# A graph network's edge stage: filter products in four row groups, half of the vector messages summed by TensorE, loop written out

## What was changed

- The filter products of the two tiles use four groups of 32 rows of `soft` (now 128 x 128 instead of 64 x 256) and `w_2` (each half loaded twice), and go to four PSUM banks: `f_ps` has two banks. PE issues all four in a row, and ACT takes them out behind one wait. `turn_ps` and `hid_ps` share one bank, `tail_ps`.
- The attributes are turned by an ordinary product with the identity, straight from the records, so POOL's copy `attr` goes. The hidden numbers of attributes come from one product with a block-diagonal `w_f1` (two blocks of 32), those of scalars from two products of 128 columns per weight.
- POOL gathers straight from `far_node`: the index copies (L1426) and the wait behind each go.
- Half of the vector messages: of the six (tile, component) pairs DVE keeps three; for the other three ACT scales `firsts` into extra slots of the message buffer, and PE adds those slots, and the scalar part of `firsts`, in two further products of 384 and 256 columns with the same one-hot weights. DVE's last add (L1669) goes. The second message buffer is a new tile of 8 slots.
- The one-hot matrix of `add_up` is made by two `tensor_scalar` instead of one `tensor_tensor`.
- The loop is written out for all 75 supertiles with constant addresses and counts; the lags reach 7 instead of 5, and the order of the stages on each engine is new.
- `interaction_nodes` issues 20 loads on SP instead of 17; the two of `w_f1` stand last, behind a memset of POOL. DVE and PE wait for all of them.

```diff
-LAGS = 5
+LAGS = 7
+def staged(stages):
+    for u in range(S + LAGS):
         for lag, stage in stages:
+            if 0 <= u - lag < S:
+                stage(u - lag)
...
+            sp.wait_ge(f1_cleared, 1)
+            for k in range(TPS):
+                sp.dma_start(c.w_f1[k * HID:k * HID + HID, k * HID:k * HID + HID], c.ins["L2_gnn_W_f1"]) \
+                    .then_inc(loaded, 16)
...
-        all_loaded = 16 * 17
+        all_loaded = 16 * 20
...
+    BY_ACT = ((0, 1), (0,))
+    SLOTS = 8
+    ADDED, RAW = 4, 7
...
-            staged(pool, [(0, gather), (1, take_fixed), (1, add_inner), (3, thirds)])
+            staged([(5, thirds), (0, gather), (2, take_q), (2, add_inner)])
...
+            def filters(u):
+                pe.wait_ge(soft_shifted, u + 1)
+                freed(pe, weights_ready, u, 1)
+                for n, to in ((0, f_ps[:, 0, :]), (1, f_ps[:, 1, :]), (2, s_ps[:, 0, :]), (3, s_ps[:, 1, :])):
+                    rows = slice(n * HID, n * HID + HID)
+                    last = nc.tensor.matmul(to, soft[rows, u % 2, :], c.w_2[rows, :], start=True, stop=True)
+                last.then_inc(filtered, 1)
...
+                nc.tensor.matmul(sum_ps[:], hot[:, u % 2, 0, :], of[:, 0, 0:FB, :], start=True, stop=False)
                 for k in range(TPS):
+                    n = 1 + len(BY_ACT[k])
+                    nc.tensor.matmul(sum_ps[:, 0:n * MUL], hot[:, u % 2, k, :], of[:, k, ADDED:ADDED + n, :],
+                                     start=False, stop=False)
+                nc.tensor.matmul(sum_ps[:], hot[:, u % 2, 1, :], of[:, 1, 0:FB, :], start=False, stop=True) \
+                    .then_inc(sums_ready, 1)
-            staged(pe, [(1, gather_near), (5, add_up), (2, turn_inner), (3, filters), (2, hidden)])
+            staged([(4, filters), (3, turn), (2, gather_near), (3, hidden), (6, add_up)])
...
-            staged(act, [(3, scale_vectors), (2, take_turned), (3, take_filter), (2, take_hidden)])
+            staged([(4, take_filter), (3, take_turned), (4, scale_vectors), (3, take_hidden), (5, scale_firsts)])
...
-            staged(dve, [(3, shift), (1, product), (0, one_hot_turned), (4, messages), (5, take_sums), (4, one_hot),
-                         (3, weigh)])
+            staged([(4, shift), (6, block_of), (7, take_sums), (5, messages), (1, one_hot_turned), (2, product),
+                    (5, one_hot), (4, weigh)])
```

More of the change, by code:

```diff
@@ L1361, in interaction_edges, with freed @@
     nc = c.nc
[L1362 to L1372, removed]
+    (hot_t_ready, near_ready, prod_ready, ip_ready, turned, turned_out, hid_ready, soft_step, soft_shifted, filtered,
+     filter_out, weights_ready, dots_ready, thirds_ready, firsts_ready, vectors_ready, step, msgs_ready, hot_ready,
+     sums_ready, sums_added, sums_cleared, index_made, q_ready) = (semaphore(c, "edge_" + n) for n in (
+         "onehots_turned", "near", "products", "inner", "turned", "turned_out", "hidden", "softplus_step", "shifted",
+         "filtered", "filter_out", "weights", "dots", "thirds", "firsts", "vectors", "step", "messages", "onehots",
+         "sums", "added", "sums_cleared", "indices_made", "near_scalars"))
     arrived = c.gathered
     places_arrived = [semaphore(c, f"places_arrived_{g}") for g in range(3)]
-    STEPS = 3
+    BY_ACT = ((0, 1), (0,))
+    BY_DVE = tuple(tuple(m for m in range(3) if m not in taken) for taken in BY_ACT)
+    SLOTS = 8
+    ADDED, RAW = 4, 7
+    def freed(engine, signal, u, ring, per=1):
+        if u >= ring:
+            engine.wait_ge(signal, (u - ring + 1) * per)
     with ExitStack() as stack, nc.Block() as block:
@@ L1465, in _, with gather_near @@
             pool.wait_ge(index_made, 1)
-            staged(pool, [(0, gather), (1, take_fixed), (1, add_inner), (3, thirds)])
+            staged([(5, thirds), (0, gather), (2, take_q), (2, add_inner)])
         @block.tensor
         def _(pe):
[L1470 to L1478, removed]
+            def gather_near(u):
+                block_of = pe.value_load(c.block_reg[0:1, u:u + 1], min_val=0, max_val=NB - 1)
+                pe.wait_ge(hot_t_ready, u + 1)
+                freed(pe, prod_ready, u, 1)
@@ L1489, in turn_inner @@
                 for k in range(TPS):
[L1490 removed]
+                    nc.tensor.transpose(inner_ps[:, k * P:k * P + P], inner[:, u % 2, k, :], c.ident[:])
                 for k in range(TPS):
[L1492 removed]
+                    last = nc.tensor.matmul(attr_ps[k * HID:k * HID + HID, :], c.recs[:, u * TPS + k, 0:HID],
+                                            c.ident[:], start=True, stop=True)
@@ new lines, in hidden @@
+                to = [hid_ps[(TPS + k) * HID:(TPS + k + 1) * HID, :] for k in range(TPS)]
+                for k in range(TPS):
+                    nc.tensor.matmul(to[k], c.w_s1[:, 2, :], inner_t[:, k * P:k * P + P], start=True, stop=False)
+                for k in range(TPS):
+                    last = nc.tensor.matmul(to[k], q[:, u % 2, :], hot_t[:, u % 3, k * P:k * P + P], start=False,
+                                            stop=True)
+                last.then_inc(hid_ready, 1)
+            def filters(u):
[5 more added lines that the diff above has]
+                last.then_inc(filtered, 1)
@@ new lines, in one_hot, with product @@
+            def one_hot(u):
+                freed(dve, sums_ready, u, 2)
+                for k in range(TPS):
+                    t = u * TPS + k
+                    last = nc.vector.tensor_scalar(hot[:, u % 2, k, :], c.iota_tile[:, 0:P], c.i_local[:, t:t + 1], None,
+                                                   ALU.is_equal)
+                last.then_inc(hot_ready, 1)
+            def product(u):
+                dve.wait_ge(near_ready, u + 1)
+                for k in range(TPS):
+                    dve.wait_ge(arrived[(u * TPS + k) % (UNROLL * TPS)], u // UNROLL * 16 + 16)
+                to = far[:, u % UNROLL, :, 0:3 * MUL]
+                nc.vector.tensor_tensor(to, near_ps[:, :, 0:3 * MUL], to, ALU.mult).then_inc(prod_ready, 1)
@@ L1637, in weigh, with shift @@
+            def shift(u):
+                dve.wait_ge(soft_step, u * 3 + 3)
+                nc.vector.scalar_tensor_tensor(soft[:, u % 2, :], hid_ps, 0.0, soft[:, u % 2, :], ALU.max, ALU.add) \
+                    .then_inc(soft_shifted, 1)
+            def weigh(u):
+                b = u % 2
+                dve.wait_ge(filter_out, (u + 1) * 2 * TPS)
+                dve.wait_ge(filtered, u + 1)
                 nc.vector.tensor_tensor(weight[:, b, :, :, :],
@@ L1657, in messages @@
+                dve.wait_ge(dots_ready, u + 1)
+                nc.vector.tensor_tensor(scaled(0), scaled(0), scaled(1), ALU.add).then_inc(step, 1)
+                dve.wait_ge(step, u * 2 + 1)
+                nc.vector.tensor_tensor(scaled(0), scaled(0), scaled(2), ALU.add).then_inc(step, 1)
+                dve.wait_ge(thirds_ready, u + 1)
+                dve.wait_ge(firsts_ready, u + 1)
                 for k in range(TPS):
-                    for m in range(3):
+                    for m in BY_DVE[k]:
+                        at = R_SH + 1 + m
@@ L1659, in messages @@
                         nc.vector.scalar_tensor_tensor(
-                            msg[:, b, k, 1 + m, :], firsts[:, k, 1, :],
-                            c.recs[:, bass.ds(u * TPS + k, 1), R_SH + 1 + m], msg[:, b, k, 1 + m, :], ALU.mult,
-                            ALU.add)
-                if not (isinstance(u, int) and u == 0):
-                    blocks.append(block_of(u - 1))
-                dve.wait_ge(step, u * STEPS + 3)
-                nc.vector.tensor_tensor(dot[:], dot[:], weight[:, b, :, 3, :], ALU.mult).then_inc(fourth_ready, 1)
@@ L1668, in messages @@
-                dve.wait_ge(fourth_ready, u + 1)
-                last = nc.vector.tensor_tensor(msg[:, b, :, 0, :], firsts[:, :, 0, :], dot[:], ALU.add)
-                last.then_inc(msgs_ready, 1)
-                dve.wait_ge(msgs_ready, made("messages", u))
-            def take_sums(u, r, turn):
-                block = blocks.pop() if blocks else block_of(u)
-                dve.wait_ge(sums_ready, made("sums", u))
-                dve.wait_ge(sums_added, free("added", u, 1))
+                            of[:, k, 1 + m, :], of[:, k, RAW, :], c.recs[:, u * TPS + k, at:at + 1], of[:, k, 1 + m, :],
@@ L1677, in take_sums @@
+                            ALU.mult, ALU.add)
+                dve.wait_ge(step, u * 2 + 2)
+                nc.vector.tensor_tensor(of[:, :, 0, :], scaled(0), weight[:, u % 2, :, 3, :], ALU.mult) \
+                    .then_inc(msgs_ready, 1)
+            def take_sums(u):
+                block = block_of(u)
+                dve.wait_ge(sums_ready, u + 1)
+                freed(dve, sums_added, u, 1)
                 to = c.sums[:, bass.ds(block, 1), :, :]
```

290 lines of the change are left out of this document (113 added, 177 removed).

## What the kernel has to compute

```
p1   = x1 @ W_pre1                          # 3 components of 128 per node
inner = sum_m p1[i, m] * p1[j, m] / 3       # 128 numbers per edge
w = (ssp(edge_attr_32 @ W_f1) @ W_f2) * (ssp([p0[i], p0[i], inner] @ W_s1) @ W_s2)
w = 4 filters of 128 numbers;  sh = edge_attr_4 (1 + 3 numbers)
scalar message  = w0*sh0*x0[j] + w3*sum_m x1[j, m]*sh[1+m] / sqrt(3)
vector message m = w1*x0[j]*sh[1+m] + w2*sh0*x1[j, m]
out[i] = sum of the messages of the edges that end in i
```

## Where the time went without the edit

| | |
|---|---|
| Median of 3 runs | 1738.77 us (1738.32 to 1747.2) |
| Profiled execution, its own time | 1742.29 us |
| Span of its trace | 1740.3 us |
| PE, DVE, ACT, POOL busy over the span | 89%, 72%, 43%, 44% |
| Mean granted TensorE clock | 0.898 of 2.4 GHz |
| Edge stage in the trace | 870 to 1586 us |

### One profiled run, no edit

How to read it: one execution, slowest core, us unless ns; L and a number is a source line. 1 busy time by engine, 2 the same in 40 slices (tenths; PEclk the granted TensorE clock), 3 DMA queues, 4 the chain that set the end, 5 groups by cost and what they waited for, 6 DMA issues and landing times. The chain is left out here.

```text
span 1740.3 us, 23387 instructions
## 1 busy us (share of the span) xinstructions
PE 1550.7 (89%) x5721; PEld 851.1 (49%) x5722; DVE 1244.4 (72%) x2250; ACT 756.7 (43%) x1764; POOL 762.1 (44%) x969
## 2 busy tenths in 40 slices
PE   5599999999977698985769999999999999995898
PEld 3255686444454698983523333333333333333343
DVE  8975798312249799893648998888899898987123
ACT  2254454000011788782135655555555555552010
POOL 0000797377306630000057777677676676750000
PEclk9799999999978698797869999899899899987899
DMA  8991000000010350001244443333333334420101
GB/s 215 51 181 45 1 2 1 7 16 16 7 43 0 110 77 1 1 1 31 85 130 122 121 121 112 105 120 120 99 119 121 101 116 121 120 64 1 55 6 42
DMA packets 96771, 122.03 MB, mean 70 GB/s; under 512 B 49835, under 2 KB 78145, under 8 KB 96705
## 3 DMA queue, kind: packets, MB, share of 16 engines
q1 hardware_dynamic: 80353, 49.65, 16.2%
q0 software_dynamic: 16352, 71.55, 13.2%
HBM read 100.80 MB, written 11.59 MB: 65 GB/s over the span
## 5 line engine op out<-in xcount | busy, mean ns | idle before, releaser
L1430 POOL DMA_INDIRECT far<-far_rows,far_index x150 | 173.3, 1155 | 121.2 <-POOL far_index L1426 112.4
L432 POOL TENSOR_SCALAR hot_i<-iota_row,il 128x128 f32<-128x128 bf16 x125 | 108.5, 885 | 179.6 <-DVE il L454 171.8
L1513 PE MATMUL f_ps<-w,soft 32*128 32x512 f32 x300 | 169.1, 643 | 9.6 <-ACT pair L1576 0.4
L613 POOL DMA_INDIRECT records<-recs,place_i x136 | 136.9, 1006 | 87.6 <-issue 40.8
L1461 POOL TENSOR_TENSOR pair<-far,pair 128x768 f32<-128x768 f32 x75 | 136.3, 1817 | 86.7 <-DVE pair L1637 86.7
L1530 PE MATMUL sum_ps<-pair,hot 128*128 128x512 f32 x300 | 159.7, 659 | 10.4 <-DVE hot L1613 10.0
L1480 PE MATMUL near_ps<-table,hot_t 128*128 x300 | 142.5, 606 | 15.9 <-DVE hot_t L1607 15.9
L1041 PE MATMUL sum_ps<-wx,prob_t 128*128 128x65 f32 x1024 | 138.8, 295 | 14.5 <-DVE prob_t L1073 14.5
L1517 PE MATMUL s_ps<-w,soft 32*128 32x512 f32 x300 | 148.4, 613 | 0.0
L1426 POOL COPY far_index<-far_node 128x1 int32 (+1 forms) x150 | 39.4, 263 | 247.3 <-DVEq L1600 247.3
L1041 PEld LDWEIGHTS sum_ps<-wx,prob_t 128*128 128x128 f32 x1024 | 136.5, 215 | 16.7 <-DVE prob_t L1073 16.7
(11 more groups left out here) (313 smaller groups left out, 3124.2 us busy)
## 6 DMA issues: line engine op xcount, KB each, us to landing
places<-local_rows SPq DMA_DIRECT2D x75, 128.0 KB, 3.2
pair<-zeros SPq DMA_DIRECT2D x1, 8576.0 KB, 59.3
s_all<-s_rows SPq DMA_DIRECT2D x8, 512.0 KB, 8.0
records<-empty_record SPq DMA_DIRECT2D x1, 2925.0 KB, 72.0
far<-far_rows,far_index POOLq DMA_INDIRECT x150, 4.3
recs<-in_edge_attr SPq DMA_DIRECT2D x1, 2176.0 KB, 26.9
records<-recs,place_i POOLq DMA_INDIRECT x136, 2.2
w_gcn<-in_L_gnn_W_gcn SPq DMA_DIRECT2D x2, 1024.0 KB, 8.2
```

The source lines that it names most:

```text
L432: nc.gpsimd.tensor_scalar(hot_i[:, g % 2, k, 1, :], c.iota_row[:], il[:, t + k:t + k + 1], None, ALU.is_equal).then_inc(hot_i_ready, 1)
L613: c.nc.gpsimd.indirect_dma_start(c.rows[:, :], bass.IndirectOffsetOnAxis(ap=c.place_i[:, t:t + 1], axis=0), c.recs[:, t, :], None).then_in ...
L1430: nc.gpsimd.indirect_dma_start(far[:, r, k, :], None, c.far[:, :], bass.IndirectOffsetOnAxis(ap=index[:, g:g + 1], axis=0)) \
L1513: nc.tensor.matmul(f_ps[:], soft[0:HID, b, k * P:k * P + P], c.w_2[0:HID, :], start=True, stop=True).then_inc(filt_f, 1)
```

## Timing with the edit

Faster: a run takes 7.0% less time than it did.

The changed kernel takes 1620.19 us (four runs, 1619.5 to 1621.87), the kernel before 1740.09 beside it: a ratio of 0.9305 [0.9278, 0.9333]. The forecast was 1644 in a range of 1600 to 1705, so sign and range held and the gain was 24 us larger than said. The span went from 1740.3 to 1618.2 us, and all of these 122.1 us lie in the edge stage: from the cast of the gather indices on DVE to the first of the closing additions it took 716.2 us (870.18 to 1586.33) and takes 593.8 now (870.93 to 1464.73).

The account below looks back on a forecast made before the run. PE and DVE both bound the old kernel at full clock (8.34 us); DVE would bound the new. 75 x 7.75 + 29 + 10 = 620 us against 716, plus 1.4, gave 1648, then 1644 after the profiled execution's 3.5; range 1600 to 1705.

Parts of the forecast that it names:

- Case A: Edge stage: DVE with its stops sets about 7.75 us a supertile, PE mostly keeps full clock; 1644 us, chance 0.46.
- Filters: PE: four filter products side by side take 1.0 us instead of 3.17, -2.17 us a supertile.
- sums: PE: 640 more columns, two passes each, on the 1.72 us of sums, +1.07 us a supertile.
- Hidden: PE: 640 columns instead of 768, between 0.9 and 1.3 us, taken as 1.25 against 1.53, -0.3 us.
- The hold of firsts: DVE: POOL's thirds delays firsts, which ends near 2.3 instead of 1.5 us, +0.8 (0 to 1.9).
- that of one_hot: DVE: one_hot's second half waits for POOL's first inner sum, +0.6 us (0 to 1.5).
- The sum without stops: DVE: a supertile's work before POOL's stops are added, 6.35 us, from 8.34 before.
- the +10 for two more lags: Ends of the edge stage: 82 steps of 80 add 0 to 15 us, taken as +10.
- B: Rival, PE's clock in the edge stage: it keeps falling, 8.4 us a supertile, 49 us more, 1693; chance 0.20.
- D: Rival, PE's filters: only two row groups run at a time, PE at 8.08 us, 25 us more, 1669; chance 0.08.
- E: Rival: POOL stops DVE through all its sums, 9.75 us a supertile, 150 us more, 1794, slower; chance 0.13.
- C: Rival: POOL's stops miss DVE's work, PE bounds at 7.14 us, 46 us less, 1598; chance 0.13.

Follow-up runs that it names:

- the first experiment: Changed kernel with all vector messages on DVE again, scale_firsts on ACT and PE's wait for it removed: 1673.26 us, 0.9612 of the kernel before.
- the best version: Changed kernel with product between take_sums and firsts on DVE, PE order near, turn, filters, hidden, ACT emptying turned values first: 1569.52 us, 0.9033 of the kernel before.

## Afterwards

### Why the prediction was right, and where 24 us were missed

**What bounds it.** Case A came about. That at full clock PE and DVE ended together before, so that shortening PE alone would bring little there, fits the first experiment: with the vector messages back on DVE, the four row groups leave a step of 8.33 us. That this is the 8.34 of the earlier trace rows is in part chance, as stops of 1.5 us stand in it for work and a wait that the change took away. And it holds for steps at full clock alone: over all steps, at 9.16 us, that kernel gains 64 us, about the 75 x 0.82 = 62 by which a step had been longer than 8.34; so PE's part does pay where the clock had fallen. The 0.24 us of idle that the prediction puts into DVE's step stand ahead of the shift with which it begins; inside it 0.15 us stand ahead of take_sums. This changes no sum.

**PE's terms.** Filters 1.07 us (said 1.0), turns 0.71 (0.73), sums 2.9 (2.8; taken from the best version, where the next group starts right behind them). Hidden took 0.92 where 1.25 was taken: of its two bounds the lower one, 0.9, was right, because narrow products of the two tiles do run side by side. The four passes of 128 columns at 1210.19 take 0.24 us, where 512 columns one after the other would take 0.43 at the 0.84 ns per column of the prediction. PE's groups add up to 7.09 here (1.07 + 0.71 + 1.49 + 0.92 + 2.9, where 7.14 was said), and in the best version the whole step is 6.90. What a change of mode costs is small: near takes 1.45 us right behind add_up, and 1.56 behind turn. The drain that the Trainium skill states in "TensorEngine Tiling (Array Packing)", Tiling Modes, was put at up to 7.5 us a step in the prediction; the trace shows no more than this 0.11 us for it at near.

**DVE's terms.** The mechanism was right, both stops were where they were said to be, and the sizes were off, in part against each other. The hold of firsts is 1.72 - 0.68 = 1.04 us (said 0.8, and 1.2 to 1.5 for firsts as a whole), that of one_hot 0.97 - 0.47 = 0.5 (said 0.6). The sum without stops is 7.56 - 1.54 = 6.02 where the working had 6.35. That is several small steps in one direction, taken from start to start: the three instructions of the dot product went from 1.15 to 1.11 us where +0.1 was put, because the wait that was meant (a start 0.44 behind the one before instead of 0.34, at 1209.11) had stood behind L1667 before (0.45); shift went down by 0.19 and not 0.13, the two half one-hots cost 0.40 and not 0.45, product and weigh are 0.08 shorter. So a step is 7.56 and not 7.75, and 75 x 0.19 = 14 us.

**POOL and ACT** stayed behind DVE, as counted: 303.01 / 52.9 = 5.7 and 278.98 / 52.9 = 5.3 us busy a supertile. The two gathers are 1.6 us apart and not 1.3, which DVE's time covers.

**Ends.** The stage less 75 steps is 593.8 - 567 = 27 us, where 39 were said: the +10 for two more lags was mis-sized, for the ends did not grow (29 before). That is 12 us. Together with the node stage, which ends 0.75 us later and not 1.4, the terms give 27 us, which is what lies between the sum's -95 and the -122 of the spans; it is 24 in the times, since the forecast had 3.5 taken off for the profiled execution. No run took the lags alone.

**The rivals.** B fell in this kernel: the clock is 1.00 in the middle. The run with one product at a time shows that the fear was of the right thing, as far as it was of products on part of the array: there the mean is 0.75. PE's idle 0.34 us a step did not bring the clock down. D fell, and its condition made by hand costs 66 us. E fell: the stops are 1.5 us, under the 2.65 from which it decides. C did not happen by itself, because the order doesn't give it, as was said; one other order does. The Trainium skill's "SBUF — State Buffer", section Who interferes with whom, states that a DVE instruction with two SBUF inputs contends with a GpSimd instruction that reads SBUF, that one in a 2-port mode (2×_2P) contends with GpSimd too, and that the one issued first keeps the other out for its whole length. The trace agrees for firsts, which ends 0.55 us behind thirds. One_hot has one tensor and one number per partition as inputs and is held as well (0.97 against 0.47), and so is the turned one-hot with product ahead of messages (0.81 against 0.34). The rows speak for the second of the two conditions: a free half one-hot takes 0.27 us for 128 columns and a turned one-hot 0.335 for 256, so 128 more columns cost some 0.07 us, where a product or sum of two SBUF tensors takes 0.41 for 256 and 0.68 for 512, some 0.13 per 128. That is an estimate, and no run tests the condition itself.

**What stays open.** How the gain divides between the four row groups and the vector messages can't be given as two numbers: undone alone, each costs 53 to 66 us, since PE and DVE lie so close together that either one takes back the gain of the other. That POOL's sum is what holds one_hot rests on orders in which the hold came and went with the inner sum beside it; no kernel with POOL's sums taken away was run. Which part of the change brought the clock back was not run alone either: it is 1.00 with four row groups and with two, and falls with one product at a time.

### What to carry to other kernels

When two engines end together, a change pays in full only if it shortens both, and undoing each half by itself shows it. Where GpSimd's elementwise sums over SBUF run beside VectorE, look at what VectorE does meanwhile, and put its instructions that read PSUM there: with the cover on TensorE kept, this made the same work some 50 us shorter. Move a stage only after looking at what it covered: the same reordering was 38 us slower with the cover lost, and 51 us faster with another stage put in its place.

### What the runs showed of the hardware

- Work added on an engine off the path made the kernel faster: two index copies a step on POOL, 17 us less, by moving a later sum off VectorE's way.
- An instruction of VectorE that is held waits for about the end of GpSimd's whole instruction: firsts ended 0.55 us behind thirds in the changed kernel, with the index copies and with one_hot ahead of product, though it started 0.64, 0.56 and 0.36 us after it. Instructions that read PSUM were not held: take_sums took 0.67 us beside thirds.
- TensorE busy on 32 of its 128 rows for 5 us in each step was granted 0.75 of its clock in the mean from 1000 to 1350 us, and the one execution took 2085 us; four such products side by side kept 1.00, and so did two and two.
- Products with 32 output columns, on different columns of the array, overlap: four passes of 128 columns in 0.24 us.
